# A decoder layer on eight cores: inputs handed over transposed, row spreading side by side, zeros multiplied at the start, a new merged order

## The edit

x is handed over a second time, transposed, and the context only transposed; the transposes on TensorE (`xt_in`, `ctx_t`) and the copies behind them are gone. Weights and columns are one array, whose first part is loaded from ScalarE's queue. Loads are issued in a new order. Query and key projections go to a bank each, and their parts are cut apart. For batch 0 `keys4` and `queries4` spread four head groups in turn into four banks, for the rest `rows_k` and `rows_q` two groups into two banks; ScalarE and VectorE share the copies. In self attention the shift rows are transposed twice, into two banks, one read by ScalarE and one by VectorE. GpSimd's cut waits for fewer of its own steps. TensorE multiplies zeros nine times before the first projection and at 14 places of the plan, two products each. `ORDER` is merged anew.

```diff
+FIRST_WARM = 9
...
-        a=[(name, "s", 0, 0) for name in ("xt_in", "qk", "v")],
-        b=[(name, "s", 1, 0) for name in ("xt_in", "qk", "v")],
-        r=[(name, "s", 1, g) for g in range(HG) for name in ("rows_k", "rows_q")],
-        s=[("rows2", "s", 0, g) for g in range(HG)] + [("scores", *tile) for tile in tiles],
+        a=[(name, "s", 0, 0) for name in ("qk", "keys4", "queries4")],
+        b=[("qk", "s", 1, 0)],
+        i=[("v", "s", b, 0) for b in range(B)],
+        r=[(name, "s", 1, h) for h in range(HG // 2) for name in ("rows_k", "rows_q")],
+        s=[("scores", *tile) for tile in tiles],
         m=list(maxima(groups)),
-        t=[("shift_rows", *group) for group in groups],
+        t=[("shift_rows2" if side == "s" else "shift_rows", side, b, g) for side, b, g in groups],
         x=[("exp", *tile) for tile in tiles],
         y=[("o_copy", *group) for group in groups],
-        u=[("sums", *tile) for tile in tiles],
-        k=[(name, "c", b, n) for b in range(B) for n in range(NSL) for name in ("ctx_t", "k")],
+        u=[("warm", "z", 0, n) for n in range(WARM)] + [("sums", *tile) for tile in tiles],
+        k=[("k", "c", b, n) for b in range(B) for n in range(NSL)],
         v=[("val", "c", b, n) for b in range(B) for n in range(NSL)],
...
+        q=[("resid", "s", b, 0) for b in range(B)],
+        p=[("prepare", "s", 0, 0)],
...
+WARM = 14
...
-USES = dict(rows_q=1, rows_k=1, xt_in=1, qk=1, v=1, ctx_t=1, k=1, val=1, max=2, shift_rows=1, o_tok=1, o_t=1, proj=1, x_t=1, q=1, logit=1,
+USES = dict(rows_q=2, rows_k=2, queries4=3, qk=2, v=1, k=1, val=1, max=2, shift_rows=1, shift_rows2=2, o_tok=1, o_t=1, proj=1, x_t=1, q=1, logit=1,
...
-                tail = (KT - 1) * P
-                sp.dma_start(ctx_in[b][:, 0:KT - 1, :], a["ctx"][b, 0:tail].rearrange("(k p) d -> p k d", p=P)
-                             ).then_inc(ctx_in_sem[b], 16)
-                sp.dma_start(ctx_in[b][0:LAST - 1, KT - 1, :], a["ctx"][b, tail:SE - 1]).then_inc(ctx_in_sem[b], 16)
-                sp.dma_start(ctx_in[b][LAST - 1:LAST, KT - 1, :], a["ctx"][b, SE - 1:SE]).then_inc(ctx_in_sem[b], 16)
-
-            sp.dma_start(x_in[0][:], a["x"][0].rearrange("(q p) d -> p q d", p=P)).then_inc(x_in_sem[0], 16)
+                for n in range(NSL):
+                    k0, kn = slice_keys(n)
+                    sp.dma_start(ctx_t[b][:, k0:k0 + kn], a["ctx"][b, :, k0:k0 + kn]).then_inc(ctx_in_sem[b][n], 16)
+
+            sp.dma_start(xT[0][:], a["xt"][0]).then_inc(xt_in_sem[0], 16)
+            sp.dma_start(sel[:].rearrange("p s t k m -> p (s t k m)"), a["sel"]).then_inc(sel_in, 16)
+            sp.dma_start(bf16_consts[:], a["bf16_consts"]).then_inc(masks_in, 16)
+            sp.dma_start(wc[:, WC_FIRST:], a["wc"][:, WC_FIRST:]).then_inc(w_rest, 16)
+            load_ctx(0)
+            sp.dma_start(xT[1][:], a["xt"][1]).then_inc(xt_in_sem[1], 16)
             sp.dma_start(ident[:], a["ident"]).then_inc(ident_in, 16)
-            sp.dma_start(w_sb[:, 0:3, :], a["w"][:, 0:3, :]).then_inc(w_first, 16)
-            sp.dma_start(cols[:], a["cols"]).then_inc(w_first, 16)
-            sp.dma_start(sel[:].rearrange("p s t k m -> p (s t k m)"), a["sel"]).then_inc(sel_in, 16)
-            load_ctx(0)
-            sp.dma_start(bf16_consts[:], a["bf16_consts"]).then_inc(masks_in, 16)
-            sp.dma_start(w_sb[:, 3:8, :], a["w"][:, 3:8, :]).then_inc(w_rest, 16)
-            sp.dma_start(x_in[1][:], a["x"][1].rearrange("(q p) d -> p q d", p=P)).then_inc(x_in_sem[1], 16)
             sp.dma_start(rows[:].rearrange("p n d -> p (n d)"), a["rows"].partition_broadcast(P)).then_inc(consts_in, 16)
+            for b in range(B):
+                sp.dma_start(x_in[b][:], a["x"][b].rearrange("(q p) d -> p q d", p=P)).then_inc(x_in_sem[b], 16)
             load_ctx(1)
...
-            pe.wait_ge(ident_in, 16)
+            pe.wait_ge(zeros_made, 1)
+            for n in range(FIRST_WARM):
+                mm(ps[:, O_BANK, :], zeros[:, 0:P], zeros[:], start=True, stop=True)
...
-            def spread_rows(dst, g, part, which):
-
-                own = slice(32 * g, 32 * (g + 1))
+            def spread_rows(dst, groups, part, which):
+
                 for j in range(HPG // 2):
                     for k in range(PARTS):
-                        last = mm(dst[:, j * S:(j + 1) * S], sel[own, which, j, k, :], part[own, k, :],
-                                  start=(k == 0), stop=(k == PARTS - 1))
-                return last
+                        for n, g in enumerate(groups):
+                            own = slice(32 * g, 32 * (g + 1))
+                            last = mm(dst[n][:, j * S:(j + 1) * S], sel[own, which, j, k, :], part[own, k, :],
+                                      start=(k == 0), stop=(k == PARTS - 1))
+                            if j == HPG // 2 - 1 and k == PARTS - 1:
+                                yield last
...
-                if name == "xt_in":
-                    pe.wait_ge(x_in_sem[b], 16)
-                    transposed(op, [x_in[b][:, qt, :] for qt in range(QT)])
+                    for j in range(USES[name]):
+                        open_bank(pe, op, j)
+                if name == "warm":
+                    if ("queries4", "s", 0, 0) in PLAN[:PLAN.index(op)]:
+                        pe.wait_ge(o_zeroed, 1)
+                    for _ in range(2):
+                        mm(ps[:, O_BANK, S:2 * S], zeros[:, 0:P], zeros[:, 0:S], start=True, stop=True)
                 elif name == "qk":
-                    pe.wait_ge(w_first, 32)
-                    wait_out(pe, ("xt_in", "s", b, 0))
-                    mm(bank(op)[:, 0:S], w_sb[:, W["sa_wq"], :], xT[b][:], start=True, stop=True)
-                    mm(bank(op)[:, S:2 * S], w_sb[:, W["sa_wk"], :], xT[b][:], start=True, stop=True
-                       ).then_inc(full(op), 1)
-                elif name == "rows2":
-                    n = ROWS2[op[1:]]
-                    if n == 0:
-                        pe.wait_ge(sel_in, 16)
-                    at_least(pe, rows2_low, n - 1)
-                    at_least(pe, rows2_high, n - 1)
-                    at_least(pe, exped, earlier(op, "scores"))
-                    dst = slot_banks(n)
+                    pe.wait_ge(xt_in_sem[b], 16)
+                    pe.wait_ge(w_first, 16)
+                    mm(bank(op, 0)[:, 0:S], w_sb[:, W["sa_wk"], :], xT[b][:], start=True, stop=True).then_inc(full(op, 0), 1)
+                    mm(bank(op, 1)[:, 0:S], w_sb[:, W["sa_wq"], :], xT[b][:], start=True, stop=True).then_inc(full(op, 1), 1)
+                elif name == "keys4":
+                    pe.wait_ge(sel_in, 16)
+                    wait_parts(pe, ("qk", side, b, 0), keys_only=True)
+                    dst = [ps[:, g, :] for g in range(HG)]
+                    for last in spread_rows(dst, range(HG), qk_part[b][:, :, S:2 * S], 1):
+                        last.then_inc(keys4_full, 1)
+                elif name == "queries4":
                     wait_parts(pe, ("qk", side, b, 0))
-                    spread_rows(dst[:, 0, :], i, qk_part[b][:, :, S:2 * S], 1).then_inc(rows2_full, 1)
-                    spread_rows(dst[:, 1, :], i, qk_part[b][:, :, 0:S], 0).then_inc(rows2_full, 1)
-                elif name == "rows_q":
-                    wait_parts(pe, ("qk" if side == "s" else "q", side, b, 0))
-                    spread_rows(bank(op), i, qk_part[b][:, :, 0:S] if side == "s" else cq_part[b][:], 0).then_inc(full(op), 1)
-                elif name == "rows_k":
-                    wait_parts(pe, ("qk", "s", b, 0))
-                    spread_rows(bank(op), i, qk_part[b][:, :, S:2 * S], 1).then_inc(full(op), 1)
+                    dst = [bank(op, j) for j in range(HG - 1)] + [ps[:, O_BANK, :]]
+                    for g, last in enumerate(spread_rows(dst, range(HG), qk_part[b][:, :, 0:S], 0)):
+                        last.then_inc(full(op, g) if g < HG - 1 else last4_full, 1)
+                elif name in ("rows_q", "rows_k"):
+                    which = 1 if name == "rows_k" else 0
+                    wait_parts(pe, ("qk" if side == "s" else "q", side, b, 0), keys_only=(name == "rows_k"))
+                    part = cq_part[b][:] if side == "c" else qk_part[b][:, :, S * which:S * which + S]
+                    dst = [bank(op, j) for j in range(2)]
+                    for j, last in enumerate(spread_rows(dst, range(2 * i, 2 * i + 2), part, which)):
+                        last.then_inc(full(op, j), 1)
...
-                    mb = bank(op).bitcast(BF16)
                     src = m_part[shift_no(side, b, i) % 2]
-                    for n in range(HPG // 2):
-                        for qt in range(QT):
-                            last = tr(mb[0:MCOLS, n * S + qt * P:n * S + (qt + 1) * P], src[:, qt, n, :], identb)
-                    last.then_inc(full(op), 1)
+                    for j in range(USES[name]):
+                        mb = bank(op, j).bitcast(BF16)
```

(150 more changed lines are left out.)

192 lines of the change are left out of this document (99 added, 93 removed).

## The computation

```python
B, S, SE, D, H, FF, E, K = (2, 256, 256, 128, 16, 512, 8, 2)   # the context drawn has 1601 rows; 16 sequences
def _attn(q_in, k_in, v_in, wq, bq, wk, bk, wv, bv, wo, bo, causal):
    Q = (q_in @ wq + bq).reshape(Bq, Sq, H, HD)
    Kp = (k_in @ wk + bk).reshape(Bq, Sk, H, HD)
    V = (v_in @ wv + bv).reshape(Bq, Sk, H, HD)
    scores = jnp.einsum('bqhd,bkhd->bhqk', Q, Kp) / jnp.sqrt(jnp.float32(HD))
    if causal:
        scores = jnp.where(jnp.tril(jnp.ones((Sq, Sk), bool)), scores, -jnp.inf)
    a = jax.nn.softmax(scores, axis=-1)
    return jnp.einsum('bhqk,bkhd->bqhd', a, V).reshape(Bq, Sq, Dm) @ wo + bo
...
x = _layernorm(x + _attn(x, x, x, ..., True), ln1_g, ln1_b)
x = _layernorm(x + _attn(x, encoder_output, encoder_output, ..., False), ln2_g, ln2_b)
x = _layernorm(x + _moe(x, router_w, router_b, e_w1, e_b1, e_w2, e_b2), ln3_g, ln3_b)   # 8 experts, top 2
```

## Baseline

| | |
|---|---|
| time before, median of 3 runs | 325.97 us (322.96 to 326.26) |
| time of the profiled execution | 323.22 us |
| span of the profiled core (1) | 321.6 us, cores 319.6 to 321.6 us |
| PE (TensorE matmul) busy | 280.9 us, 87% |
| DVE (VectorE) busy | 230.8 us, 72% |
| ACT (ScalarE) busy | 212.2 us, 66% |
| POOL (GpSimd) busy | 118.9 us, 37% |
| mean granted TensorE clock, core 1 | 0.966 |

### Profiler output for the unedited kernel

How to read it: one execution, slowest core, us unless ns; L and a number is a source line. 1 busy time by engine, 2 the same in 40 slices (tenths; PEclk the granted TensorE clock), 3 DMA queues, 4 the chain that set the end, 5 groups by cost and what they waited for, 6 DMA issues and landing times.

```text
span 321.6 us, 8806 instructions; the slowest of 8 cores (319.6 to 321.6 us)
## 1 busy us (share of the span) xinstructions
PE 280.9 (87%) x2678; PEld 152.2 (47%) x2678; DVE 230.8 (72%) x464; ACT 212.2 (66%) x323; POOL 118.9 (37%) x192
## 2 busy tenths in 40 slices
PE   1699899998999999999999998899884799999990
PEld 0556446743243433333333333333321489989980
DVE  1356656468798889888888889899437367788874
ACT  1124776665457788777778767888896277867760
POOL 7001364451320582100001238388597026431322
PEclk9999999998799999999999999999999599999997
DMA  5820112751010100595000103213022000000001
GB/s 137 257 59 3 49 53 57 157 151 52 0 51 3 50 3 5 111 162 108 2 2 2 35 3 85 81 35 100 4 68 65 1 2 0 3 0 3 1 2 33
DMA packets 13599, 16.04 MB, mean 50 GB/s; under 512 B 2658, under 2 KB 9572, under 8 KB 13556
## 3 DMA queue, kind: packets, MB, share of 16 engines
q1 hardware_dynamic: 13556, 15.48, 19.4%
HBM read 12.75 MB, written 2.72 MB: 48 GB/s over the span
## 4 chain that ended last, share of the span: by engine, by line
PE 66%; DVE 12%; issue 10%; POOL 5%; ACT 2%; DMA 2%; DVEq 1%; POOLq 0%; SPq 0%; ACTq 0%
PE ps L567 15%; PE ps L605 11%; PE ps L522 8%; PE ps L621 4%; DVE m_raw_c L1000 3%; PE ps L770 2%; PE ps L683 2%; PE ps L627 2%; PE ps L677 2%; PE ps L755 2%; PE ps L756 2%; PE ps L757 2%; PE ps L772 2%; PE ps L771 2%; DMA cols<-in_cols 2%
## 5 line engine op out<-in xcount | busy, mean ns | idle before, releaser
L1000 DVE TENSOR_REDUCE m_raw_c<-ps 128x1 f32<-128x512 f32 x192 | 121.8, 685 | 18.4 <-PE ps L605 16.6
L864 ACT ACTIVATE pt<-ps 128x1024 f32<-128x1024 f32 (+1 forms) x120 | 116.8, 995 | 27.1 <-PE ps L522 16.4
L567 PE MATMUL ps<-pt,vc 128*9 128x256 f32 (+1 forms) x832 | 61.3, 388 | 1.4 <-ACT pt L864 0.5
L605 PE MATMUL ps<-kx,qx 64*128 64x512 bf16 x192 | 51.8, 387 | 3.9 <-DVE m_raw_c L1000 2.6
L522 PE MATMUL ps<-qx,kx 64*128 64x256 bf16 (+1 forms) x416 | 39.6, 272 | 5.7 <-ACT pt L864 2.6
L1227 POOL TENSOR_TENSOR m_part<-mx,negone 128x8 bf16<-128x8 f32 x16 | 3.5, 219 | 92.5 <-DVE mx L1020 40.6
L801 ACT ACTIVATE ht<-ps,cols 128x256 f32<-128x256 f32 x64 | 25.5, 473 | 10.7 <-PE ps L757 8.4
L605 PEld LDWEIGHTS ps<-kx,qx 64*128 64x128 bf16 x192 | 14.8, 93 | 36.9 <-issue 34.5
L522 PEld LDWEIGHTS ps<-qx,kx 64*128 64x128 bf16 (+1 forms) x416 | 14.8, 95 | 33.1 <-issue 31.8
L567 PEld LDWEIGHTS ps<-pt,vc 128*9 128x9 f32 (+1 forms) x832 | 15.2, 90 | 25.7 <-issue 20.5
L855 ACT COPY qx<-ps 3x512 bf16<-3x512 bf16 x32 | 18.4, 574 | 8.4 <-PE ps L700 8.0
(11 more groups left out here) (181 smaller groups left out, 460.3 us busy)
## 6 DMA issues: line engine op xcount, KB each, us to landing
stage<-in_w SPq DMA_DIRECT2D x16, 256.0 KB, 2.8
kx<-ck_scr SPq DMA_DIRECT2D x16, 150.1 KB
ck_scr<-k_part SPq DMA_DIRECT2D x18, 128.0 KB, 3.0
kx<-ck_scr SPq DMA_DIRECT2D x16, 100.1 KB
ctx_in<-in_ctx SPq DMA_DIRECT2D x2, 768.0 KB
kx<-ck_scr SPq DMA_DIRECT2D x16, 50.0 KB
rows<-in_rows SPq DMA_DIRECT2D x1, 512.0 KB, 8.2
sel<-in_sel SPq DMA_DIRECT2D x1, 384.0 KB, 5.8
```

The costliest lines, as they stand in the source:

```text
L567: last = mm(o_ps[32 * h:32 * h + VC, q0:S], v[0:r, kt, hg * HPG + h, :], p[0:r, hd, j * nq:(j + 1) * nq], start=(kt == 0), stop=(kt == per ...
L605: last = mm(bank(op, hd), qx[b][own, 2 * g + j, qt * P:(qt + 1) * P], kx[b][own, 2 * g + j, c * BANK:(c + 1) * BANK], start=True, stop=True)
L864: av(pt[k % PT][0:r, :, 0:w], slot_banks(n)[0:r, :, 0:w], ACT.Exp, scale=SCALE).then_inc(exped, 1)
L1000: rmax(raw[:, c:c + 1], bank(op, hd), AX.X).then_inc(emptied(op, hd), 1)
```

## Forecast, written ahead of the run

The prediction took TensorE in order of plan as the bound, VectorE close behind. Savings less extra transposes and zeros gave net about 10 us, 13 us with the earlier start's 3 us: 313 us, range 305 to 321.

## On the chip

The edit saved 7.5% of the run time.

The changed kernel takes 300.97 us (median, 300.83 to 301.31) against 326.12 us before (322.96 to 326.3): ratio 0.9251, 95% interval 0.9195 to 0.9308, some 24 us less. The prediction was 313 us with 305 to 321. Ratios leave out executions in which one half of the chip ran slower at a lower clock, so a ratio can differ by a per cent from the quotient of the medians beside it.

The account below looks back on a forecast made before the run.

Parts of the forecast that it names:

- routing and experts keep their work: Late stretch from 245 us: work unchanged, so the idle time and the clock of 0.50 recur, only earlier.
- the forecast 13: Whole kernel: net about 10 us of TensorE work saved, 13 us with the 3 us of the earlier start.
- The rule of the sum: Ahead of the routing: work taken from TensorE mostly leaves the span, if VectorE's maxima can start earlier too.
- The spreads: Self-attention spreads (14.7 us) and cross ones (5.6 us): about 10 us go if four or two at a time overlap.
- The beginning: First maxima at about 12.5 instead of 18.67 us: 3 us from earlier operands, 3 us from cut, side-by-side spreads and zeros.
- The zeros: Planned products of zeros on TensorE: entered as a cost of at most 3 us.
- VectorE's extra copies: Eight shift copies of about 0.57 us, 4.6 us, may cost back 1 to 2 us in cross attention.
- The doubled shift transposes: Eight extra groups of four shift transposes on TensorE: a cost of about 3 us, 0.38 us each.
- The forecast other side: VectorE becomes the limit, saved TensorE time turns idle, about 328 us; slower by over 1% had chance 0.04.

## Afterwards

### Why the prediction was wrong

**Main cause.** The 24 us come from the newly merged order fitted to the edited code, in two places: about 12 us before the first cross maximum (VectorE's row maxima of cross attention), and 8 us between the last cross maximum and the last sum (TensorE's products of exponentials and values), where the routing lies. With all edits of the change but the old order the kernel took 325.87 us, ratio 1.001 (0.996 to 1.007). With all edits and the new order only up to the 21st tile of the cross maxima it took 312.34 us; with all of it 300.97 us. The new order brought nothing by itself either: on the old code it cost about 21 us (347.92 us). The old and the new code do not have the same operations, so each order had to be translated for the other code, and one translation of each was timed; better ones may exist. As tested, edits and order are no two terms of a sum: the edits paid only in the new order, and the new order only with the edits.

**The step that failed: routing and experts keep their work, so the idle stretch from 245 us and the clock of 0.50 behind it should recur.** The prediction gave this part no gain. The work was the same, its place was not. Before, TensorE's fixed order had the transpose of batch 0's routing weights ahead of sums whose data were ready. It waited 5.1 us for those weights (VectorE's r_comb), and from 250 to 255 us its granted clock was 0.50, that is 1.2 GHz. In the changed kernel the wait is 0.6 us and the clock there 1.00, and the span from the last cross maximum to the last sum shrank by 8.3 us (from 27.3 to 19.0 us). Moving only this one step behind sums in the old kernel gave 318.66 us, ratio 0.974 (0.966 to 0.983), about 8 us less, and 6.1 us less between the last cross maximum and the last sum. With all edits, the new order of the second half took 7.5 us out of the same place (26.5 to 19.0 us), whichever order the first half had. Part of the 8.3 us may be that less is left there: 16 instead of 18 exponentials and 144 instead of 160 sums start behind the last cross maximum. The profile before showed TensorE 0.59 of 5 us busy in this stretch; the question that was not asked is what TensorE waited for in it, and whether the new order has the same operation at the same place. The whole miss, 12 us, is mostly this term: 8 us that the sum set to zero. Of the rest, 2 us were won ahead of it beyond the forecast 13, and the traced execution of the kernel before was 3 us below its median (323.22 against 326.12 us).

**The rule of the sum: work taken from TensorE leaves the span.** This step failed as well. It gave about the right size for the part ahead of the routing (12.1 us at the first cross maximum, 15.4 us at the last, where 13 us were forecast for all), and that is luck in part, as the rule takes no account of the order. With all edits in the old order the same work was taken away, and nothing came out of it: VectorE's first maximum came 5.6 us earlier (13.8 instead of 19.4 us), the first cross maximum did not (73.5 against 71.4 us). From 40 to 60 us TensorE was busy 15.1 to 16.1 us on the eight cores, instead of 19.5 of 20 us, and from 62 to 90 us its clock was 0.70 to 0.76, instead of 0.88. The saved work turned into waits, and the clock was low, which made the remaining work longer. That the low clock cost part of the time is read from the trace; how much was not isolated. In that kernel TensorE's busy time was 276.9 us, in the changed one 266.1 us, for the same products.

**The spreads (products with selection matrices): about 10 us of busy time go as head groups overlap.** This was about right. The busy time fell from 20.3 to 8.1 us, by overlap and by pace. Pace: in the kernel before, 24 spreads took 4.40 us from 13 us on, and 2.36 us when zeros were its only change; for the 48 spreads of batch 0, which took 8.8 us, that is about 4 us (an estimate from these rows). The other 8 us are overlap. The 48 cross spreads show it alone, as their products lasted 268 ns in all three kernels: 5.6 us before, 4.2 us with the changed kernel's groups one after the other, 3.3 us interleaved. The kernel with the groups one after the other took 302.14 us, 1.2 us more than with them interleaved, for 2.8 us of busy time (10.9 against 8.1 us). It kept much of the overlap, as 48 spreads took 2.47 us in it; what the whole overlap is worth on the kernel's time was not tested. The Trainium skill, TensorE: Matmul & The Clock Gate, Part 3: Packing small matmuls — row/col tiling, gives 3.07 times for four products of 32 rows and 512 columns side by side. Here, with 256 columns, 48 interleaved products took 1.49 us, and 2.36 us for 24 with hardly any overlap make about 4.7 us for 48: 3.2 times (an estimate), which agrees; against the groups one after the other it is 1.66 times (2.47 / 1.49).

**The beginning: first maxima at about 12.5 us.** This held: TensorE's scores for them start at 11.8 us, 18.67 us before. So did the reason: without the zeros a pair of projections took 1.19 instead of 0.59 us, 48 spreads 2.75 instead of 1.49 us, the first cross maximum came 4.1 us later, and the kernel took 305.06 us, ratio 0.939 (0.929 to 0.949) against 0.925. The 4.1 us did not all reach the end: in the traced execution 1.4 us of them were left, in four of six 4 to 5 us. The zeros were entered as a cost of at most 3 us; they are busy for 7.5 us, and still the kernel is about 4 us faster with them (1 to 8 in the interval). The Trainium skill, TensorE: Matmul & The Clock Gate, Part 1: The HAM clock gate, What's actually happening, says that "the default state is throttled, and activity releases the throttle". The durations of this case agree: 1.19 us for a pair of projections without zeros and 0.59 us behind them, while the granted clock of the profile reads 1.00 in both.

**VectorE's extra copies: they may cost back 1 to 2 us.** No such cost was seen, though no run isolated it: VectorE's eight shift copies took 3.4 us, where 4.6 were forecast, and its busy time fell from 230.8 to 226.2 us. From 120 to 200 us ScalarE was busy 66.3 us against 61.6 us before. The doubled shift transposes cost 1.7 us of busy time on TensorE (6.5 to 8.2 us), where 3 were forecast. The forecast other side, VectorE as the limit with 328 us, did not happen.

### What to carry to other kernels

Where engines run fixed lists, a saving on one engine is worth what the order makes of it: price the new order at the waits of the old one, and for each low-density stretch name the instruction that waits and look up where it stands in the new list. A wait of TensorE can be dearer than its length: the one of 5.1 us here was followed by a granted clock of 0.50; when work is taken from TensorE without closing its gaps, look for the loss in the granted clock. One step moved in a fixed order gave 8 us of 326 here, more than interleaving 144 small products (1.2 us). To price an overlap by a run, look up in its trace whether the overlap is really gone.

### What the runs showed of the hardware

The profile's granted clock does not tell the pace of TensorE at the very start: it read 1.00 from 0 to 20 us both with and without zeros, while the same pair of projections took 0.59 and 1.19 us. On these cores the clock entries of the traces begin later, each with the full clock: at 4.9 us in the changed kernel, at 19.6 us in it without zeros, and at 26.7 us on core 1 of the kernel before. What lies ahead of the first entry is shown as 1.00, but products start there at half pace: in the kernel before, spread products start 213 ns apart from 13 us on and 109 ns apart behind 26.7 us. So the mean clock of 0.966 of that core leaves its slow first 26.7 us out.

Products that use different 32 rows of the array overlap even when they are issued group after group, six products to a group: 48 of them took 2.47 us, where products of one group start 109 ns apart (48 of these would be 5.2 us, an estimate). With one product of each group in turn they took 1.49 us.

Zeros multiplied early do not by themselves secure the pace. In the kernel before with zeros as its only change, the spreads from 11.8 us took 2.36 instead of 4.40 us, and then, after two waits of 0.98 and 0.66 us, the granted clock was 0.50 from 20 to 30 us although TensorE was busy all 10 us; the first cross maximum started at 72.1 us, against 71.4 us without zeros. In the changed kernel, whose plan has zeros between the later operations as well, the clock stayed at 1.00 up to 70 us, although TensorE waited 1.01 us at 9.7 us; then it was 0.66 from 70 to 80 us. What sets the clock in these stretches was not isolated.
